# An attention and mixture-of-experts layer: dividing the value sums by token tiles and staging the last head quad in two halves

## What was changed

The three units of a quad are dealt out anew. Unit 0 now has all that tiles 1 and 2 need (key block 0 for both, and blocks 2 and 3), unit 1 the key blocks 0 and 1 for tile 0 and blocks 0 and 4 for tile 3, unit 2 the 64-column products of the global rows with blocks 2 to 7. The columns of the units stay 512, 512 and 384; a quad has 13 products where it had 11. In the last quad unit 0 is summed in PSUM bank 0, and the order of the units there makes tiles 1 and 2 complete after unit 0. Their copy (on VectorE, as is that of tiles 0 and 3), transposes, division, projection and first layer norm are put ahead of those of tiles 0 and 3. The third pair of score banks of the last quad goes, the transposes back of quad 2 move from step 22 to step 24, and a Sqrt on one column is run on ScalarE after the last Exp. y is kept in the order 1, 2, 0, 3 (`SLOT`) in what the feed-forward products read.

The diff, without most of its context and without the four places in which token slices of the feed-forward part become `slot(t)`:

```diff
@@ -65,6 +65,9 @@
     PARTS = 4
+    HALVES = [(1, 2), (0, NT - 1)]
+    TILES = [slice(1, 3), slice(0, NT, 3)]
+    SLOT = [2, 0, 1, 3]
     HEAD_ROWS = PARTS * HD
@@ -84,20 +87,10 @@
     SCORE_PRODUCTS = [
-        [(0, 0, 0, Q)],
-        [(1, 0, 0, TB)],
-        [],
+        [(0, 0, TB, 2 * TB), (2, 2 * TB, TB, TB), (3, 3 * TB, 2 * TB, TB)],
+        [(0, 0, 0, TB), (0, TB, 3 * TB, TB), (4, 2 * TB, 3 * TB, TB), (1, 3 * TB, 0, TB)],
+        [(i, HALF * (i - 2), 0, HALF) for i in range(2, NB)],
     ]
-    col = TB
-    for i in range(2, NB):
-        u = 1 if i < NT else 2
-        if i == NT:
-            col = 0
-        SCORE_PRODUCTS[u].append((i, col, 0, HALF))
-        col += HALF
-        if i <= NT:
-            SCORE_PRODUCTS[u].append((i, col, TB * (i - 1), TB))
-            col += TB
     UNIT_COLS = [p[-1][1] + p[-1][3] for p in SCORE_PRODUCTS]
@@ -105,7 +98,7 @@
     BACK_LAG, FEATURE_LAG = 4, 2
-    BACK_STEP = {0: STEPS + BACK_LAG, 1: 3 * STEPS + 1, 2: 3 * STEPS + BACK_LAG}
+    BACK_STEP = {0: STEPS + BACK_LAG, 1: 3 * STEPS + 1, 2: NQ * STEPS}
     FEATURE_STEP = {1: BACK_STEP[1] + FEATURE_LAG}
@@ -132,16 +125,15 @@
     RING_TAIL = 7
-    PROJECTION_BANKS = (0, 1, 3, 7)
+    PROJECTION_BANKS = (3, 0, 7, 5)
     ring_bank = [RING_BANKS[r % 3] if r <= LAST_ROWS else RING_TAIL for r in range(len(ring_entries))]
...
-    SCORE_PAIRS = (2, 4, 0)
-    THIRD_FROM = ring_step[LAST_ROWS] + 1
-    score_pair = [n % 2 if n < THIRD_FROM else (n - THIRD_FROM + 2) % 3 for n in range(NSTEPS)]
+    SCORE_PAIRS = (2, 4)
+    score_pair = [n % 2 for n in range(NSTEPS)]
@@ -218,7 +210,7 @@
         bst, mv = sb("bst", [128, NT, 6]), sb("mv", [128, NT, 2])
-        eps = sb("eps", [128, 2])
+        eps, root = sb("eps", [128, 2]), sb("root", [128, 1])
         std, rstd, nmr = sb("std", [128, NT]), sb("rstd", [128, NT]), sb("nmr", [128, NT])
@@ -226,9 +218,9 @@
         VALUE_BANKS = (2, 3, 4, 6)
-        SUMS = 6
-        Y_BANK = (4, 5)
-        BACK_BANK, FEATURE_BANK = 2, 4
+        SUMS, EARLY_SUMS = 6, 0
+        Y_BANK = (7, 4)
+        LAST_BANK = (1, 2)
         FIRST_UPS = 3
@@ -266,13 +258,14 @@
         s_pv, s_oacc = sem("values_summed"), sem("quad_output_copied")
-        s_last_oacc = sem("last_quad_output_copied")
+        s_last_oacc = [sem(f"last_quad_output_copied{h}") for h in range(2)]
         s_rc = sem("reciprocal_sums_ready")
...
         s_bs, s_ba = sem("ln1_stats"), sem("ln1_mean_var")
+        s_root = sem("root_table_loaded")
         s_std, s_rstd, s_nm = sem("ln1_std"), sem("ln1_rstd"), sem("ln1_shift")
@@ -303,7 +296,11 @@
         NP = len(W_PIECES)
-        HALF_TOKS = [slice(Q // 2 * h, Q // 2 * h + Q // 2) for h in range(2)]
+
+        SLOT_TOKS = [slice(Q // 2 * h, Q // 2 * h + Q // 2) for h in range(2)]
+
+        def half_of(w, h):
+            return w.rearrange("p (t n) -> p t n", n=TB)[:, TILES[h], :]
@@ -323,6 +320,12 @@
         LATE_SMALL, LATE_BIAS_AT = 2, 2 + KD
+
+        def last_back(h):
+            return ps[:, LAST_BANK[h], 0:2 * TB]
+
+        def last_features(h):
+            return ps[:, LAST_BANK[h], 2 * TB:4 * TB].rearrange("p (t n) -> p t n", n=TB)
@@ -524,29 +527,24 @@
                     act.activation(oacc[done % 2], ps[:, SUMS, :], ACT.Copy).then_inc(s_oacc, 1)
-            act.wait_ge(s_pv, NQ * UNITS)
-            act.wait_ge(s_ring, ring_index("back", 1) + 1)
-            for h in range(2):
-                act.activation(oacc[1][:, HALF_TOKS[h]], ps[:, SUMS, HALF_TOKS[h]], ACT.Copy).then_inc(s_last_oacc, 1)
+            act.wait_ge(s_init, SETUP_DVE)
+            act.activation(root[:, :], eps[:, 0:1], ACT.Sqrt).then_inc(s_root, 1)
...
                 act.wait_ge(s_yt, h + 1)
-                act.activation(yh[:, :, HALF_TOKS[h]], ps[:, Y_BANK[h], :].rearrange("p (k n) -> p k n", k=KD), ACT.Copy, scale=SX)\
+                act.activation(yh[:, :, SLOT_TOKS[h]], ps[:, Y_BANK[h], :].rearrange("p (k n) -> p k n", k=KD), ACT.Copy, scale=SX)\
                     .then_inc(s_yh, 1)
-
-            act.wait_ge(s_init, SETUP_DVE)
-
...
                 act.wait_ge(s_feat, h + 1)
-                act.activation(ath[:, KD - 1, HALF_TOKS[h]], ps[:, FEATURE_BANK + h, 0:Q // 2], ACT.Copy, scale=SX)\
+                act.activation(half_of(ath[:, KD - 1, :], h), last_features(h), ACT.Copy, scale=SX)\
                     .then_inc(s_ah1, 1)
...
                     y_high(0)
-                t = 2 * h
-                act.wait_ge(s_ba, t + 2)
-                act.activation(std[:, t:t + 2], mv[:, t:t + 2, 1], ACT.Sqrt, bias=eps[:, 0:1]).then_inc(s_std, 1)
+                t = HALVES[h][0]
+                act.wait_ge(s_ba, 2 * h + 2)
+                act.activation(std[:, TILES[h]], mv[:, TILES[h], 1], ACT.Sqrt, bias=eps[:, 0:1]).then_inc(s_std, 1)
                 act.wait_ge(s_nm, h + 1)
@@ -722,6 +720,9 @@
                 elif kind == "back":
+                    if q == 2:
+                        dve.wait_ge(s_pv, (NQ - 1) * UNITS + 1)
+                        dve.tensor_copy(half_of(oacc[1], 0), half_of(ps[:, EARLY_SUMS, :], 0)).then_inc(s_last_oacc[0], 1)
                     normalize(q, r)
@@ -729,46 +730,59 @@
-            for h in range(2):
-                o = ps[:, BACK_BANK + h, 0:Q // 2].rearrange("p (t g d) -> p t g d", t=2, g=4)
-                tiles, q = slice(2 * h, 2 * h + 2), NQ - 1
+            def normalize_last(h):
+                o = last_back(h).rearrange("p (t g d) -> p t g d", t=2, g=4)
+                tiles, q = TILES[h], NQ - 1
                 dve.wait_ge(s_back, h + 1)
...
                                   ALU.mult).then_inc(s_norm, 1)
+
             def last_features_low(h):
                 dve.wait_ge(s_ah1, h + 1)
-                dve.scalar_tensor_tensor(atl[:, KD - 1, HALF_TOKS[h]], ps[:, FEATURE_BANK + h, 0:Q // 2], SX,
-                                         ath[:, KD - 1, HALF_TOKS[h]], ALU.mult, ALU.subtract).then_inc(s_al1, 1)
-
+                dve.scalar_tensor_tensor(half_of(atl[:, KD - 1, :], h), last_features(h), SX,
+                                         half_of(ath[:, KD - 1, :], h), ALU.mult, ALU.subtract).then_inc(s_al1, 1)
...
-            last_features_low(0)
-            last_features_low(1)
-            for h in range(2):
-                tiles = slice(2 * h, 2 * h + 2)
-                for t in range(2 * h, 2 * h + 2):
-                    dve.wait_ge(s_op, t + 1)
+            def first_stats(h):
+                for n, t in enumerate(HALVES[h]):
+                    dve.wait_ge(s_op, 2 * h + n + 1)
                     dve.bn_stats(bst[:, t, :], attended(t)).then_inc(s_bs, 1)
-                for t in range(2 * h, 2 * h + 2):
-                    dve.wait_ge(s_bs, t + 1)
+                for n, t in enumerate(HALVES[h]):
+                    dve.wait_ge(s_bs, 2 * h + n + 1)
                     dve.bn_aggr(mv[:, t, :], bst[:, t, :]).then_inc(s_ba, 1)
+
+            def first_scale(h):
+                tiles, (t, t2) = TILES[h], HALVES[h]
                 dve.wait_ge(s_std, h + 1)
...
                 dve.wait_ge(s_rstd, h + 1)
-                t = 2 * h
                 dve.tensor_scalar(nmr[:, t:t + 1], mv[:, t, 0:1], rstd[:, t:t + 1], -1.0,
                                   ALU.mult, ALU.mult).then_inc(s_nm, 1)
-                dve.tensor_scalar(y[:, t + 1, :], attended(t + 1), mv[:, t + 1, 0:1], rstd[:, t + 1:t + 2],
+                dve.tensor_scalar(y[:, t2, :], attended(t2), mv[:, t2, 0:1], rstd[:, t2:t2 + 1],
                                   ALU.subtract, ALU.mult).then_inc(s_y2, 1)
-            for h in range(2):
+
+            def y_low(h):
                 dve.wait_ge(s_yh, h + 1)
-                dve.scalar_tensor_tensor(yl[:, :, HALF_TOKS[h]], ps[:, Y_BANK[h], :].rearrange("p (k n) -> p k n", k=KD), SX,
-                                         yh[:, :, HALF_TOKS[h]], ALU.mult, ALU.subtract).then_inc(s_yl, 1)
+                dve.scalar_tensor_tensor(yl[:, :, SLOT_TOKS[h]], ps[:, Y_BANK[h], :].rearrange("p (k n) -> p k n", k=KD), SX,
+                                         yh[:, :, SLOT_TOKS[h]], ALU.mult, ALU.subtract).then_inc(s_yl, 1)
+
+            normalize_last(0)
+            dve.wait_ge(s_pv, NQ * UNITS)
+            dve.tensor_copy(half_of(oacc[1], 1), half_of(ps[:, SUMS, :], 1)).then_inc(s_last_oacc[1], 1)
+            last_features_low(0)
+            normalize_last(1)
+            first_stats(0)
+            last_features_low(1)
+            first_scale(0)
+            first_stats(1)
+            first_scale(1)
+            y_low(0)
+            y_low(1)
@@ -1085,13 +1099,17 @@
                     pe.wait_ge(s_v, 4)
-                if u == 0 and q >= 1:
+                early = q == NQ - 1 and u == 0
+                if early:
+                    pe.wait_ge(s_free, LAST_ROWS + 1)
+                elif u == q // (NQ - 1) and q >= 1:
                     pe.wait_ge(s_oacc, q)
-                for i, src, dst, w in SCORE_PRODUCTS[u]:
```

(76 more changed lines are left out.)

## What the kernel has to compute

```python
# B=4, L=1024, D=256, 16 heads of 16; blocks of 128; block 0 is global
def attention(x, w_qkv, b_qkv, w_out, b_out):
    bi = arange(L) // 128
    glob = bi % 24 == 0
    allowed = (bi[:, None] == bi[None, :]) | glob[:, None] | glob[None, :]
    mask = where(allowed, 0.0, -inf)
    q, k, v = split(x @ w_qkv.T + b_qkv, 3)                 # (B, 16, L, 16) each
    attn = softmax(einsum('bhqd,bhkd->bhqk', q * 16**-0.5, k) + mask)
    out = einsum('bhqk,bhkd->bhqd', attn, v)
    return heads_joined(out) @ w_out.T + b_out

def ffn(x):                                                 # 64 routed experts, top 8
    probs = softmax(x @ router_w + router_b)
    tw, ti = top_k(probs, 8); tw = tw / sum(tw)
    routed = sum over e of weight_e(tw, ti) * (silu(x @ w1[e] + b1[e]) @ w2[e] + b2[e])
    shared = sum over 2 of silu(x @ sw1 + sb1) @ sw2 + sb2
    return routed + shared

x = layernorm(x + attention(x))
x = layernorm(x + ffn(x))
```

## Where the time went without the edit

| | us |
|---|---|
| median of 3 runs | 191.06 (190.39 to 191.1) |
| the profiled execution's own time | 190.6 |
| span of the slowest core in it (core 4) | 188.8 |
| spans of the eight cores | 186.4 to 188.8 |
| PE busy in the span | 173.6 (92%) |
| DVE busy | 126.5 (67%) |
| ACT busy | 108.8 (58%) |
| POOL busy | 65.2 (35%) |

### Its profile

The page is one execution under the profiler, slowest core; times in us unless marked ns, Lnnn a source line. Parts: engine busy times, 40 slices in busy tenths (PEclk is TensorE's granted clock), DMA queues, the critical chain, the costliest instruction groups (busy, mean ns, idle before and its releaser), DMA issues.

```text
span 188.8 us, 4728 instructions; the slowest of 8 cores (186.4 to 188.8 us)
## 1 busy us (share of the span) xinstructions
PE 173.6 (92%) x1956; PEld 119.6 (63%) x1956; DVE 126.5 (67%) x256; ACT 108.8 (58%) x174; POOL 65.2 (35%) x96
## 2 busy tenths in 40 slices
PE   5979988898898997999999999999999999999990
PEld 5825655465566675867767666766666667666780
DVE  6657989897974517667436497667788754455573
ACT  2447423856576646699447467666686755444642
POOL 8003999999999999900000000000000000000000
PEclk9999999999999999999999999999999999999999
DMA  4994659602540505060018999950779940000003
GB/s 98 125 388 151 140 126 201 222 5 102 174 177 5 224 3 222 0 224 2 0 31 187 210 210 213 296 222 2 177 201 213 213 92 0 0 3 0 0 0 111
DMA packets 8468, 23.47 MB, mean 124 GB/s; under 512 B 1112, under 2 KB 2072, under 8 KB 7168
## 3 DMA queue, kind: packets, MB, share of 16 engines
q1 hardware_dynamic: 7248, 16.63, 35.9%
q0 software_dynamic: 1056, 6.03, 9.4%
q10 hardware_dynamic: 144, 0.52, 1.6%
HBM read 20.16 MB, written 0.66 MB: 110 GB/s over the span
## 4 chain that ended last, share of the span: by engine, by line
PE 76%; DVE 11%; DMA 6%; ACT 2%; issue 2%; SPq 1%; DVEq 0%; ACTq 0%
PE ps L913 57%; DMA xk<-x_keys 5%; DVE mx L677 5%; PE ps L1092 4%; PE ps L924 2%; PE ps L1022 2%; PE ps L1065 2%; DMA qs<-xk 2%; PE ps L1077 1%; DVE gx L677 1%; PE ps L1025 1%; PE ps L938 1%; PE ps L1041 1%; DVE rows L693 1%; PE ps L1183 1%
## 5 line engine op out<-in xcount | busy, mean ns | idle before, releaser
L913 PE MATMUL ps<-gh,probs 128*128 128x256 f16 x320 | 54.4, 273 | 0.0
L913 PE MATMUL ps<-xh,gh 128*128 128x512 f16 (+1 forms) x172 | 47.8, 364 | 0.7 <-ACT xh L534 0.7
L565 ACT ACTIVATE wa<-ps,bcol 128x512 f32<-128x512 f32 x40 | 27.3, 685 | 31.8 <-PE ps L913 31.7
L913 PE MATMUL ps<-gl,probs 128*128 128x256 f16 x160 | 43.6, 273 | 0.0
L913 PEld LDWEIGHTS ps<-gh,probs 128*128 128x128 f16 x320 | 31.3, 98 | 11.3
L519 ACT ACTIVATE probs<-ps 128x1024 f32<-128x1024 f32 (+1 forms) x24 | 22.4, 951 | 11.2 <-PE ps L1077 10.9
L913 PE MATMUL ps<-xh,gl 128*128 128x512 f16 (+1 forms) x86 | 24.3, 364 | 0.0
L913 PEld LDWEIGHTS ps<-xh,gh 128*128 128x128 f16 x172 | 16.6, 98 | 11.2 <-ACT xh L534 1.2
L436 POOL TENSOR_TENSOR gl<-graw,gh 128x512 f16<-128x512 f32 x20 | 22.5, 1151 | 0.0
L677 DVE TENSOR_REDUCE mx<-ps 128x2 f32<-128x512 f32 x32 | 20.4, 685 | 2.5 <-PE ps L1022 2.1
L799 DVE TENSOR_TENSOR probs<-xk,probs 128x512 f16<-128x512 f32 x32 | 21.9, 684 | 0.1
(11 more groups left out here) (167 smaller groups left out, 257.7 us busy)
## 6 DMA issues: line engine op xcount, KB each, us to landing
graw<-w_ffn SPq DMA_DIRECT2D x5, 1024.0 KB, 8.3
graw<-w_ffn POOLq DMA_DIRECT2D x5, 1024.0 KB, 5.5
ks<-gate_rows SPq DMA_DIRECT2D x6, 512.0 KB, 10.5
qs<-gate_rows SPq DMA_DIRECT2D x4, 512.0 KB, 12.4
last_spread<-gate_rows SPq DMA_DIRECT2D x4, 512.0 KB, 14.2
wa<-w_attn SPq DMA_DIRECT2D x2, 256.0 KB, 7.4
xk<-x_keys ACTq DMA_DIRECT2D x1, 512.0 KB, 6.4
xk<-x_keys SPq DMA_DIRECT2D x1, 512.0 KB, 8.7
```

Source lines behind the costliest of these rows:

```text
L565: act.activation(hs[c % 4], ps[:, c % U_BANKS, :], ACT.Silu, bias=bcol[:, c:c + 1], scale=1.0 / (SX * SW)).then_inc(s_silu, 1)
L913: last = pe.matmul(dst, s, m, start=start and n == 0, stop=stop and n == len(terms) - 1, skip_group_check=skip)
```

## Timing with the edit

The kernel now needs 1.2% more time.

The changed kernel took 193.13 us as the median of five executions (192.72 to 193.24), the kernel before 190.88 us (190.39 to 191.10): a ratio of 1.0121, interval 1.0097 to 1.0145. The change made the kernel slower by about 2.25 us. The prediction had 190.8 us and a range up to 191.7.

A forecast was written before the change was run, and what follows sets the result against it. One chain through TensorE, from value sums to transposes of y, was taken to set the end: last sum 0.2 us later, 0.5 saved after, 0.3 in all, against at most 0.1 per quad for narrower products; 190.8 us, range 189.8 to 191.7.

The forecast's parts named there:

- The step that failed: Value sums and scores of all quads: equal columns in narrower products cost at most 0.1 us per quad, partly hidden by VectorE's maxima.
- The slower rival of the prediction: Narrow matmuls cost by number, 21 ns each, and each delay stalls VectorE's ring in all four quads: near 192.2 us; chance 0.11.
- The end of the last quad: TensorE's chain from value sums to transposes of y: last sum ends 0.2 us later, 0.5 us saved after, 0.3 in all.
- the first part: Last quad up to the last value sum's end: about 0.2 us later than the 67.91 us of before.
- the second: From the last sum's end to the transposes of y: 5.9 us instead of 6.45 us, 0.5 us saved.
- The table load: ScalarE's Sqrt table load of 1.28 us, which ended just as the variances came: moving it only keeps it hidden.

## Looking back

### Why the prediction was wrong

**The cause.** The slowdown of 2.25 us is TensorE standing still for want of its own instructions, and, on half of the cores, its clock falling after it had stood still. The change splits wide products into narrower ones of the same total columns: 13 per quad instead of 11, which makes 96 more matmuls and so 192 more TensorE instructions in attention. In the changed kernel TensorE reached the end of a 16 KB piece of its instruction stream at 53.5 to 55.1 us, while the next piece had just landed or lay behind a 1024 KB weight transfer; it stood still for 0.9 to 3.0 us on seven of eight cores, on the eighth for 1.4 us one piece earlier, and on five for another 0.7 to 1.2 us near 65 us. On four cores the granted clock then fell from 1.00 to 0.50 for a while, which cost 0.8 to 1.2 us more (a value sum took 1.91 us there and 1.07 us on a core whose clock stayed). With the two weight transfers that run in attention cut to a quarter and every instruction kept, the stretch from early attention to the first feed-forward product fell from 48.34 to 45.35 us, below the 45.94 us of the kernel before. With nothing but the narrower products put into the kernel before, the time was 1.0147 times that of before, interval 1.0104 to 1.0191, with the same standstill at the same matmul.

**The step that failed.** The prediction priced the narrower products by columns and allowed at most 0.1 us per quad. As busy time that was right: a value sum of 512 columns took 0.99 us with 24 matmuls where it had taken 0.98 us with 8, and the sum of 384 columns took 0.79 to 0.80 us with 48 where it had taken 0.79 with 40 (the 0.86 us that the prediction read is that of the very last sum). What it left out is that each matmul is two instructions, a weight load and a product, that have to be brought by DMA, in the same microseconds in which the weights are brought. No term of the sum stood for that; the term that was missing measured 2.99 us in the median of the cores (48.34 - 45.35), standstill and lower clock together.

**The slower rival of the prediction came near by number, not by reason.** It put 192.2 us on narrow matmuls that cost 21 ns each, 16 more of them per quad. There are 24 more per quad (2052 - 1956 = 96 in all), which at that price would have been near 192.8 us, nearer still to the measured 193.13. The sums above show no such price, so this is luck.

**The end of the last quad.** Forecast: the last value sum ends 0.2 us later, the path from there to the transposes of y is 0.5 us shorter, 0.3 us saved in all. In the changed kernel with the two weight transfers cut, core 4, chain of waits, no gap among these lines:

```profile
62.67 0.99 PE ps L1111 x24
...
64.47 1.00 PE ps L1111 x32
65.47 0.59 PE ps L1056 x4
...
66.28 0.80 PE ps L1111 x48
...
73.20 0.54 PE ps L1208 x4
```

From the start of the last quad's first sum to the end of its last, at 67.07 us, it was 4.40 us (before: 4.59), and from there to the transposes of y 6.13 us (before: 6.45). Both parts are shorter, 0.51 us in all. So the direction was right, the first part had the wrong sign and the second was 0.2 us too hopeful. TensorE now works through the last steps without the idle time that it had spent waiting for the last Exp.

**The table load.** The load of the Sqrt table was forecast to stay hidden, and did: in the changed kernel it took 1.28 us on ScalarE, from 68.78 to 70.06 us, while TensorE was at transposes and at the last sum (69.71 to 70.51 us).

**Third pair of score banks.** The change takes a third pair of PSUM banks from the scores of the last quad, and the prediction gave its loss no price. With the two weight transfers cut, core 4, the steps of the last quad followed each other on TensorE, and no wait for Exp is among them; the 1.0 us that the profile of the changed kernel blames on Exp ended 1.47 us behind the landing of a piece of instructions, exactly two pieces (512 instructions) behind the first gap.

**Left open.** When a piece is asked for was not measured, nor why TensorE starts again only 1.2 to 1.6 us after the landing, nor why the clock fell on some of the cores that had stood still and not on others (core 4 stood still for 1.99 us and kept it). The gain of the new order by itself is seen in the profile, 0.5 to 0.8 us, and lies within the intervals of the times.

### What to carry to other kernels

Splitting matmuls at equal columns cost the array almost nothing here (0.98 to 0.99 us for a sum), and the instruction stream 2 us: count the instructions per microsecond of a dense stage, and look at whether a large transfer runs while the next piece of instructions is due. A wait named "issue" between two matmuls of one unbroken group, at the same instruction number on several cores, points to that case; compare its end with the landings of the instruction queue. It can be told from the rest by moving the boundaries with work that costs nothing elsewhere, or by shrinking the transfer in front.

### What the runs showed of the hardware

- TensorE's instructions came in pieces of 16 KB, one for about 256 instructions (15 for 3978, 16 for 4173), each 0.9 to 1.2 us in most transfers.
- After a piece landed late, TensorE started again 1.2 to 1.6 us later, in each of the gaps over 0.55 us at these boundaries in six kernels.
- In the kernels before and after, the transfers of 1024 KB in attention took 3.1 to 4.6 us. In the changed kernel the piece that the first gap waited for began within 0.25 us of the end of such a transfer on all eight cores (54.55 us behind a transfer up to 54.5 us on core 4).
- After a gap of 1.4 to 3.0 us in TensorE's work, the granted clock fell from 1.00 to 0.50 on four of eight cores of the changed kernel, 0.4 to 2.0 us behind the restart; on a core with a gap of 1.99 us it did not fall.
- The profile can blame such a gap on an engine that merely finished during it: 1.0 us was put down to ScalarE's Exp, which ended at 67.19 us, inside the gap; the bank that the waiting product takes had been read by an earlier Exp, over by 65.95 us.
- The kernel before is close to the same edge: it had gaps of up to 0.5 us at these numbers on four cores, and with the two transfers cut still 0.8 us at number 2235 on three.
